# Attention on eight cores: products of probabilities and V for two steps at a time

## The edit

The product with V is issued only in slots whose step number is even and above zero, and then for the two steps before that one, one right after the other. The last two steps are done after the last slot. `probs` has four buffers instead of two, and ScalarE waits for a buffer of four steps back. A wait for the Exp results of all but the last step is put ahead of three idle matmuls at the end.

```diff
@@ -68,6 +68,7 @@
 
 SC, MXB, ACC, MISC = 0, 3, 6, 7
 ROT = 3
+PAIR = 2
 PAD_BANKS = (SC, SC + 1, SC + 2)
 PIECE_BANKS = (MXB + 2, ACC, ACC, ACC)
 SECOND_BANKS = (SC, SC + 1, SC + 2, ACC)
@@ -223,7 +224,7 @@
         rest = qkf[:].rearrange("c w (i n) -> c (w i) n", n=HALF)
         parts_all = sb("parts_all", [P, 2, PARTS, N], BF16)
         parts = parts_all[0:C]
-        probs = sb("probs", [P, 2, HG, HALF])
+        probs = sb("probs", [P, 2 * PAIR, HG, HALF])
         acc_sb = [sb(f"acc_sb{i}", [P, HALF]) for i in range(HALVES)]
         den = [sb(f"den{i}", [P, HALF]) for i in range(HALVES)]
         lc = [sb(f"lc{i}", [P, DW]) for i in range(HALVES)]
@@ -231,7 +232,7 @@
         den_rows = sb("den_rows", [P, QT * P])
         on = [sb(f"on{i}", [P, HALF]) for i in range(HALVES)]
         q0, k1, kd = on[0], den[0], den[1]
-        raise_by = probs[:].rearrange("p t h n -> p (t h) n")
+        raise_by = probs[:, 0:2].rearrange("p t h n -> p (t h) n")
         MR = HG * QT
         hm = [sb(f"hm{i}", [P, HG, QT, HALVES]) for i in range(2)]
         negm = [sb(f"negm{i}", [P, MR]) for i in range(2)]
@@ -767,7 +768,7 @@
                         kt = (a - first) * several + n
                         for j in range(HG):
                             mm = pe.matmul(ps[VW * j:VW * (j + 1), ACC, tile * P:tile * P + queries],
-                                           V[b][:, kt, HG * g + j, :], probs[:, a % 2, j, n * queries:(n + 1) * queries],
+                                           V[b][:, kt, HG * g + j, :], probs[:, a % (2 * PAIR), j, n * queries:(n + 1) * queries],
                                            start=a % HSTEPS == 0 and n == 0, stop=a % HSTEPS == HSTEPS - 1)
                         if n == several - 1:
                             mm.then_inc(pv_done, 1)
@@ -809,16 +810,19 @@
                             score_t(a, j)
                         if slot < ALL:
                             score_m(slot, j)
-                        if a and j:
-                            prob_v(a - 1, j)
+                        if a and a % PAIR == 0 and j:
+                            for before_ in range(a - PAIR, a):
+                                prob_v(before_, j)
                         if j == 2:
                             do_jobs(slot)
                     for i in SECOND.get(slot, ()):
                         project_second(i)
 
+                pe.wait_ge(exp_done, HG * (ALL - 1))
                 keep_warm(3, SCORE_BANKS[HG * (ALL - 1) - 1])
                 for j in range(1, HG):
-                    prob_v(ALL - 1, j)
+                    for a in range(ALL - PAIR, ALL):
+                        prob_v(a, j)
 
                 done, spreads = 0, 0
                 for slot, more, halves, idle in TAIL:
@@ -1010,12 +1014,12 @@
                         if a is not None and a < ALL:
                             if j == 0:
 
-                                wait(act, pv_done, a - 1)
+                                wait(act, pv_done, a - 2 * PAIR + 1)
                             if a == 0 and j == 0:
 
                                 act.wait_ge(max_done, SHARED)
                             act.wait_ge(st_ready, HG * a + j + 1)
-                            nc.scalar.activation(probs[:, a % 2, j, :], ps[:, SCORE_BANKS[HG * a + j], :], ACT.Exp,
+                            nc.scalar.activation(probs[:, a % (2 * PAIR), j, :], ps[:, SCORE_BANKS[HG * a + j], :], ACT.Exp,
                                                  scale=SCALE).then_inc(exp_done, 1)
                         if j == 2:
                             if a and a % HSTEPS == 0:
```

## What the kernel has to compute

```python
x: (16, 96, 32, 32)
qkv = jnp.einsum('bnc,oc->bno', xt, w_qkv)
q, k, v = (qkv[0], qkv[1], qkv[2])
attn = jnp.einsum('bhnd,bhmd->bhnm', q, k) * SCALE
attn = jax.nn.softmax(attn, axis=-1)
out = jnp.einsum('bhnm,bhmd->bhnd', attn, v)
...
x = x + _L0_conv_ref(_gn(x), ...)   # attention
x = x + _L1_conv_ref(_gn(x), ...)   # mixture of experts
```

## Baseline

| | before |
|---|---|
| median of 3 runs | 277.09 us (277.05 to 278.39) |
| the profiled execution | 276.49 us |
| its span, slowest core | 274.6 us |
| spans of the 8 cores | 270.3 to 274.6 us |
| TensorE busy | 265.8 us (97%) |
| VectorE busy | 196.3 us (71%) |
| ScalarE busy | 168.2 us (61%) |
| mean granted TensorE clock, slowest core | 0.934 |
| granted clock of core 0 from 50 to 240 us | 1.00 |

### Profiler output for the unedited kernel

One profiled execution on the slowest core, in us unless ns is written; L12 is line 12 of the kernel. 1 busy time (PEld: TensorE's weight loads), 2 busy tenths in 40 slices (PEclk: granted clock), 3 DMA queues, 4 the chain that ended last, 5 costly groups with the idle time before them and its releaser, 6 DMA issues.

```text
span 274.6 us, 3825 instructions; the slowest of 8 cores (270.3 to 274.6 us)
## 1 busy us (share of the span) xinstructions
PE 265.8 (97%) x1325; PEld 94.8 (35%) x1327; DVE 196.3 (71%) x423; ACT 168.2 (61%) x330; POOL 55.2 (20%) x75
## 2 busy tenths in 40 slices
PE   6999999999999999999999999999999999999993
PEld 2334345433232332322332322332334232266461
DVE  3674446698988888888899898889895343446732
ACT  2274444577677786776677776676777777604610
POOL 9643302290760200120020021002033000002000
PEclk9995555999999999999999999999999999999967
DMA  6312544410245164100000010000001000000101
GB/s 134 76 57 60 144 134 125 120 56 0 74 145 155 62 160 104 42 3 2 0 2 6 0 41 4 0 0 4 5 0 41 4 0 0 0 2 0 58 29 38
DMA packets 8249, 12.96 MB, mean 47 GB/s; under 512 B 3368, under 2 KB 5288, under 8 KB 7792
## 3 DMA queue, kind: packets, MB, share of 16 engines
q1 hardware_dynamic: 8000, 12.54, 17.3%
q10 hardware_dynamic: 224, 0.11, 0.2%
HBM read 9.30 MB, written 3.19 MB: 46 GB/s over the span
## 4 chain that ended last, share of the span: by engine, by line
PE 94%; DVE 2%; DMA 1%; issue 0%; ACT 0%
PE ps L769 23%; PE ps L729 22%; PE ps L744 18%; PE ps L685 5%; PE ps L574 4%; PE ps L583 3%; PE ps L593 2%; PE ps L841 2%; PE ps L547 2%; PE ps L563 2%; PE ps L651 2%; PE ps L604 2%; PE ps L662 1%; PE ps L618 1%; DMA X<-in_x 1%; PE ps L644 1%
## 5 line engine op out<-in xcount | busy, mean ns | idle before, releaser
L1018 ACT ACTIVATE probs<-ps 128x512 f32<-128x512 f32 x256 | 132.6, 600 | 43.0 <-PE ps L729 43.0
L1314 DVE TENSOR_REDUCE hm<-ps 128x1 f32<-128x512 f32 x224 | 139.6, 682 | 22.0 <-PE ps L744 21.8
L729 PE MATMUL ps<-Qs,Ks 111*128 111x512 bf16 x256 | 94.0, 381 | 0.9 <-ACT qkf L923 0.7
L744 PE MATMUL ps<-Ks,Qs 108*128 108x512 bf16 x224 | 85.8, 388 | 0.2 <-DVE hm L1314 0.2
L769 PE MATMUL ps<-probs,V 128*32 128x512 f32 x512 | 68.2, 605 | 0.0
L729 PEld LDWEIGHTS ps<-Qs,Ks 111*128 111x128 bf16 x256 | 24.4, 98 | 68.1 <-ACT probs L1018 43.8
L744 PEld LDWEIGHTS ps<-Ks,Qs 108*128 108x128 bf16 x224 | 22.2, 99 | 28.9 <-DVE hm L1314 15.2
L1435 POOL TENSOR_TENSOR mparts<-mts,ones 16x128 bf16<-16x128 f32 x16 | 6.2, 390 | 124.8 <-ACT mts L930 124.2
L583 PE MATMUL ps<-den,on 12*128 12x512 f32 x32 | 18.7, 1025 | 0.0
L769 PEld LDWEIGHTS ps<-probs,V 128*32 128x32 f32 x512 | 10.1, 108 | 24.3 <-ACT probs L1018 23.2
L1160 DVE CUSTOM_DVE_ANT_0 probs<-ps,probs 128x512 f32<-128x512 f32 x16 | 10.7, 689 | 9.8 <-PE ps L583 9.8
(11 more groups left out here) (133 smaller groups left out, 201.2 us busy)
## 6 DMA issues: line engine op xcount, KB each, us to landing
Ks<-k_scratch SPq DMA_DIRECT2D x12, 288.0 KB
Qs<-q_scratch SPq DMA_DIRECT2D x24, 144.0 KB
k_scratch<-parts_all SPq DMA_DIRECT2D x6, 192.0 KB, 3.0
q_scratch<-parts_all SPq DMA_DIRECT2D x3, 288.0 KB, 3.1
X<-in_x SPq DMA_DIRECT2D x4, 192.0 KB, 4.8
den<-r_scratch SPq DMA_DIRECT2D x3, 256.0 KB
out<-res SPq DMA_DIRECT2D x3, 192.0 KB, 2.1
Qs<-mparts SPq DMA_DIRECT2D x24, 4.0 KB, 1.7
```

The costliest lines, as they stand in the source:

```text
L729: mm = pe.matmul(ps[:, bank, n * queries:(n + 1) * queries], Ks[0:ROWS, b, g, j, kt * P:(kt + 1) * P], Qs[0:ROWS, b, half, g, j, tile * P: ...
L744: pe.matmul(ps[:, MXB + m % ROT, :], Qs[0:PAIRS, b, half, g, h, qt * P:(qt + 1) * P], Ks[0:PAIRS, b, g, h, kh * HALF:(kh + 1) * HALF], sta ...
L1018: nc.scalar.activation(probs[:, a % 2, j, :], ps[:, SCORE_BANKS[HG * a + j], :], ACT.Exp, scale=SCALE).then_inc(exp_done, 1)
L1314: nc.vector.tensor_reduce(hm[u % 2][:, h, qt, kh:kh + 1], ps[:, MXB + n % ROT, :], AX.X, ALU.max).then_inc(max_done, 1)
```

## A guess before measuring

The prediction took a cycle of three engines through three score banks each as the bound. 26 pairs at +0.59 us give +15 us, less about 1 to 2 us given back: +13.5 us, so 290.5 us, range 284 to 297.

## Timing with the edit

Run time went up by 2.4%.

| | before | after |
|---|---|---|
| median | 277.74 us (277.05 to 279.45, 4 runs) | 284.73 us (282.61 to 286.44, 4 runs) |
| ratio after / before | | 1.0238, 95% interval 1.0134 to 1.0342 |
| spans of the 8 cores, profiled execution | 270.3 to 274.6 us | 276.8 to 280.7 us |
| attention stage, each core | 185.84 to 185.86 us | 193.94 to 193.98 us |

The account below looks back on a forecast made before the run.

Parts of the forecast that it names:

- The opening reading, that VectorE already shared the limit before: Kernel before: three engines cycle through three score banks each; TensorE 97% busy, VectorE idling 0.37 us per 2.84 us slot.
- That the slot without products gives TensorE no lead: Attention slots without products: only three maxima banks, 0.62 us each, leave VectorE at most 1.59 us of work.
- The cost of a pair, +0.59 us: Two searched slots: 8 × 0.62 + 1.31 idle = 6.27 us against 5.68; 26 pairs give +15 us.
- TensorE's slack would take in the small jobs and the late slots would save 1 to 2 us: Attention stage: absorbed small jobs, plus fewer matmul switches in late slots without maxima, give back about 1 to 2 us together.
- The rival, VectorE not starved and fewer switches a gain, about 272 us: VectorE's work slides into slots without products; halved switches, 0.1 to 0.25 us each, shorten TensorE's chain; chance of faster 0.05.
- The clock could fall with more idling of TensorE: Granted clock, 1.00 from 50 to 240 us, could drop with more TensorE idling, which would be worse still; no size given.

## Looking back

### Why the prediction was right in direction and in the mechanism of the loss, and too high in size

**Main cause, shown.** Two products of probabilities and V in a row keep TensorE from making searched scores for 1.86 us instead of 1.00. VectorE, which takes the maxima, can hold at most three score banks of work, and it runs dry for 1.08 us in each pair of slots. In a pair its own 8 × 0.609 = 4.87 us and this idle time make 5.95 us, more than the 5.69 that the two slots took before. The attention stage grew from 185.85 to 193.96 us on every core. The proof is the interaction: with each maximum cut to half of its columns, the change made the same stage shorter, from 184.06 to 179.22 us; with one eighth cut off, two slots took 5.62 us and the stage 185.09, under the 185.85 of the kernel before. Four buffers with single products took the time of before (ratio 0.9978, 0.9935 to 1.0021), so the buffers do not count; the added wait at the end stands behind the point at which all of the loss had been made. With the two products of a pair parted by two pairs of scores in the same slot the stage took 190.33 us, between the two: the direction fits, the saving of 0.08 us per pair was smaller than the 0.09 to 0.26 expected.

**The opening reading, that VectorE already shared the limit before: wrong.** With VectorE's work halved in the kernel before, products still started 2.85 us apart. TensorE alone set the slot: eight scores at 0.22, the switch of 0.09 (the last score ahead of a product starts 0.31 us before it) and a product of 1.00 make 2.85 us. The last searched score of a slot had been taken to wait for VectorE; it started 0.21 us after the score ahead of it, no later than the others. VectorE's 0.37 us of idle time per slot was spare, not a share of the bound. The right reading is a maximum of two sums. A fully loaded VectorE idles for the time from the last searched score ahead of a product to the next maximum, less the work that its banks hold then: 0.32 to the product, the product, 0.22 for a transposed score, and 0.42 from a searched score's start to its maximum. That work is 1.73 us, 0.10 short of three maxima (3 × 0.609 = 1.83), since a freed bank gets its next score a little after the next maximum has begun. With double products the cycle is eight maxima and this idle time, that is five maxima + 0.32 + 1.86 + 0.22 + 0.42 + 0.10 = five maxima + 2.92 us = 5.97 per pair, over TensorE's 16 × 0.22 + 0.09 + 1.86 = 5.47. With single products it would be, by an estimate from the same terms, four maxima and the idle time, one maximum + 2.06 us = 2.67 us per slot, under TensorE's 2.85. The sums for pairs were met by runs: 5.96 measured, 5.62 with 448 columns (5 × 0.5425 + 2.92 = 5.63), and 5.45 with 256, where TensorE takes over. No run shows the 2.67, since TensorE's 2.85 hides it.

**That the slot without products gives TensorE no lead: right.** TensorE waited for VectorE 43.0 us in 110 waits between 60 and 205 us, instead of 11.2 us in 51. Only banks can hold a lead, and there are three. The Trainium skill, "PSUM — Partial Sum Buffer", section "Specifications (TRN2)", gives eight banks of 512 fp32 values per partition; this kernel has all eight in use (three, three, one accumulator, one for small jobs), so no fourth one was at hand.

**The cost of a pair, +0.59 us: mis-sized, the step that made the forecast twice too high.** It was worked out as 8 × 0.62 us of maxima and 1.31 of idle time, 6.27 us, and 26 such pairs made +15 us. It measured 5.96 - 5.69 = +0.27, and in place of the +15 us the attention stage grew by 8.1 and the total by 7.0. Three terms were off in the same direction. VectorE's work behind the last searched score was put at 1.59 us, as in the kernel before; it is 152.18 + 4.87 - 155.32 = 1.73 us, since TensorE now issues the last score the moment a bank comes free, with three full maxima left. The double product was put at 1.95 us and holds TensorE for 1.86, so the second one adds 0.86 to the first one's 1.00. A maximum was put at 0.62 us, the mean of four in a row, and takes 0.609 in a row of eight. Together 0.14 + 0.09 + 0.09 = 0.32 us of the 6.27 forecast. The Trainium skill, "VectorE: DVE Perf Modes", section "The perf-mode tier table (the rule you actually need)", says that a reduction runs at 1× from any source, and its section "The TRN2 errata — SBUF-src ops pay a fixed extra latency per instruction" gives VectorE a clock of 0.96 GHz; an estimate from that page is 64 / 0.96 = 0.067 us for 64 columns. The trace agrees: 0.609 - 0.5425 = 0.067 us.

**TensorE's slack would take in the small jobs and the late slots would save 1 to 2 us: wrong, nothing came back.** Read from the products' starts on core 0, the stage up to the end of the last product made in the searched part took 206.66 - 53.46 = 153.20 us before and 213.20 - 51.88 = 161.32 after: that is all of the 8.1 us. About 0.4 us were lost up to the first double product. Of the 25 pairs behind it 17 took 5.96 us and lost 3.7 together, six with more small jobs took 6.18 and lost 0.38 each, and two with a product for V took 7.60, where the two slots before took 3.77 + 2.98, and lost 0.86 each. So the slots with small jobs lost more than the plain ones, not less. Behind that point both kernels took the same, 32.66 and 32.63 us. The timeline of a late pair of the kernel after, core 0, shows where the gain of its back-to-back product went:

```profile
231.69 0.82 PE L730 MATMUL ps<-Qs,Ks 111*128 111x512 bf16 x3
...
232.34 1.02 PE L652 MATMUL ps<-xn,w_sb 96*128 96x512 f32 x2
...
233.21 1.03 PE L730 MATMUL ps<-Qs,Ks 111*128 111x512 bf16 x4
...
233.41 0.75 DVE L1199 TENSOR_SCALAR parts_all<-ps,b_sb 128x512 f32<-128x512 f32 x1 [2.22 <-PE ps L652]
234.21 0.30 PEld L652 LDWEIGHTS ps<-xn,w_sb 96*128 96x128 f32 x2 [0.47 <-DVE parts_all L1199]
234.21 1.12 PE L652 MATMUL ps<-xn,w_sb 96*128 96x512 f32 x2
...
235.17 0.38 PE L730 MATMUL ps<-Qs,Ks 111*128 111x512 bf16 x1
...
235.49 1.92 PE L770 MATMUL ps<-probs,V 128*32 128x512 f32 x16
...
237.34 0.39 PE L730 MATMUL ps<-Qs,Ks 111*128 111x512 bf16 x1
```
From 231.69 to 237.34 it takes 5.65 us, as two single slots did (5.66). The two small matmul jobs (L652) of a pair now follow closely, and the second had to wait for VectorE (L1199) to empty the only bank for such jobs: it starts at 234.21, 1.00 us after the first of four scores that need 4 × 0.22, and holds TensorE until 235.17, 0.96 us where the first job took 0.87. The products save 0.14 us and one switch of 0.09; the wait of 0.12 and the longer job take 0.21 back. Other late pairs were not taken apart in this way.

**The rival, VectorE not starved and fewer switches a gain, about 272 us: not this kernel, but it names a true effect.** With VectorE's maxima at half width the change gave 269.86 us against 271.64 for the single products, and took 4.8 us off the attention stage. The saving exists, and in these runs it appears only where VectorE has room.

**The clock could fall with more idling of TensorE: not seen.** The granted clock stayed 1.00 in the attention stage of all eight cores after the change.

### What to carry to other kernels

Before work on the producer is batched, compare the time for which it will then be away with what its consumers hold: banks times the time per bank. If the hole, with the latency into and out of the queue, is longer, the consumer idles by the difference in every cycle; spare time of the producer elsewhere did not help here. Write the cycle of each engine as a sum and take the larger, for before and after alike: here max(2.85, 2.67) per slot became max(5.47, 5.97) per pair, and an engine that was busy for only 2.48 of 2.85 us became the bound.

### What was unexpected

The end of the program, behind attention, took about 32.1, 33.6 or 35.2 us on different cores of one execution with the same instructions. The granted clock goes with it. Stretches of 2 us (busy us and counts of PE, PEld, DVE, ACT, POOL; then the clock, DMA share, GB/s), core 0 of the kernel before, and then core 3:

```profile
260.00:262.00 2.00, 2.00 (x12) 1.07 (x11) 1.01 (x6) 0.58 (x1) 0.00 (x0) 1.00 0.00 0
262.00:264.00 2.00, 2.00 (x6) 0.94 (x5) 0.00 (x0) 0.58 (x1) 0.00 (x0) 0.58 0.00 0
264.00:266.00 2.00, 2.00 (x8) 1.54 (x7) 1.50 (x3) 0.00 (x0) 0.00 (x0) 0.50 0.00 0
```
```profile
262.00:264.00 2.00, 2.00 (x12) 1.61 (x12) 1.50 (x3) 0.00 (x0) 0.00 (x0) 1.00 0.00 0
```
On core 0 TensorE was busy all the time from 260 to 262 us at 2.4 GHz, and as busy when the clock fell within the next stretch to 1.2 GHz (0.50). Core 3, as busy, kept 2.4 GHz. Core 0 took 35.2 us for the end and core 3 32.1, one reason why totals scatter by 1% where the attention stage repeats to 0.05 us. The same fall can come inside attention: with 448 columns one core had a granted clock of 0.53 and then 0.62 between 212 and 216 us and its stage took 186.54 instead of 185.09 us; with the products parted one core had 0.50 and then 0.67 between 216 and 220 us, and its stage took 192.01 instead of 190.33. TensorE was busy throughout there too. What set the fall off on one core and not on the other was not tried and stays open.
